# Subtraction of the low parts in the gated experts' split moved from VectorE to GpSimd

## What was changed

GpSimd does the subtraction of `hidden_low` in place of VectorE, with the same operands and the same semaphores, and the planner's assumed cost for it is 1.4 us in place of 0.6. As every engine's order comes from the planner, all orders may change with it.

```diff
--- before.py
+++ after.py
@@ -1505,7 +1505,7 @@
                behind=[("gat_make", lambda i: 12 * (MH * self.routed[i][0] + self.routed[i][1] + 1))])
         st.add("v", "gat_hc", self.weigh, n * NR, 0.66, lambda i: rank(i // NR) + 0.24, closes=lambda i: ("gat_s", i))
         st.add("act", "gat_hh", self.keep_hidden, n * MH, 0.52, of_block(0.245))
-        st.add("v", "gat_hl", self.hidden_low, n * MH, 0.6, of_block(0.246))
+        st.add("pool", "gat_hl", self.hidden_low, n * MH, 1.4, of_block(0.246))
         st.add("pe", "gat_down", self.down, n * MH * TC, 0.33, lambda i: rank(i // (MH * TC)) + 0.25,
                opens=lambda i: ("gat_d", i // (MH * TC), i % TC // 2) if i // TC % MH == 0 and i % 2 == 0 else None)
         st.add("v", "gat_fx", self.update, TC * n, 0.43, of_tile(0.3),
@@ -1701,9 +1701,9 @@
             act.wait_ge(self.s["down"], n - 2)
         act.activation(self.hp[:, n % 3, 0, :], self.hT[:, n % 3, :], ACT.Copy).then_inc(self.s["hh"], 1)
 
-    def hidden_low(self, v, n):
-        v.wait_ge(self.s["hh"], n + 1)
-        v.tensor_tensor(self.hp[:, n % 3, 1, :], self.hT[:, n % 3, :], self.hp[:, n % 3, 0, :], ALU.subtract
+    def hidden_low(self, pool, n):
+        pool.wait_ge(self.s["hh"], n + 1)
+        pool.tensor_tensor(self.hp[:, n % 3, 1, :], self.hT[:, n % 3, :], self.hp[:, n % 3, 0, :], ALU.subtract
                         ).then_inc(self.s["hl"], 1)
 
     def down(self, pe, i):
```

## The computation

```python
x = x + L0_attn(ln(x)); x = x + L0_xattn(ln(x), ctx); x = x + L0_ffn(ln(x))
x = x + L1_attn(ln(x))        # a recurrence over the 1024 tokens: h = tanh(xi[t] + h @ Wh.T + bh)
x = x + L1_xattn(ln(x), ctx)
# L1_ffn
shared_out = silu(xf @ shared_gate_w.T) * (xf @ shared_up_w.T) @ shared_down_w.T
combine = route(xf)           # 4 of 16 experts for each token
h = silu(einsum('sc,ech->esh', xf, gate_w)) * einsum('sc,ech->esh', xf, up_w)
routed = einsum('esh,ehc->sc', h * combine.T[:, :, None], down_w)
x = x + shared_out + routed
```

## Where the time went without the edit

| | before |
|---|---|
| time, median of 3 runs | 1412.26 us (1410.08 to 1412.88) |
| profiled execution, its time | 1410.35 us |
| profiled execution, span | 1408.3 us |
| mean granted clock of TensorE | 0.977 |
| TensorE matmul busy | 1353.7 us (96%) |
| VectorE busy | 849.8 us (60%) |
| ScalarE busy | 630.1 us (45%) |
| GpSimd busy | 39.4 us (3%) |

### Its profile

One profiled execution on the slowest core, in us unless ns is written; L12 is line 12 of the kernel. 1 busy time (PEld: TensorE's weight loads), 2 busy tenths in 40 slices (PEclk: granted clock), 3 DMA queues, 4 the chain that ended last, 5 costly groups with the idle time before them and its releaser, 6 DMA issues.

```text
span 1408.3 us, 48623 instructions
## 1 busy us (share of the span) xinstructions
PE 1353.7 (96%) x19876; PEld 918.5 (65%) x19876; DVE 849.8 (60%) x2678; ACT 630.1 (45%) x2842; POOL 39.4 (3%) x60
## 2 busy tenths in 40 slices
PE   4798979999999999999999999999999999999998
PEld 2455436777756777776577777766667776765654
DVE  6757774268775225979661225758555565447585
ACT  2163304833524784253248876553253435433422
POOL 2000000000000000000000000000000000000000
PEclk9899989999999999999999999989999999989999
DMA  5746100021000002110000003310000200001000
GB/s 139 122 124 128 37 1 3 3 50 16 3 2 3 3 3 34 40 34 3 2 3 3 3 3 108 81 30 2 2 2 3 55 3 3 17 3 39 2 16 15
DMA packets 45471, 40.20 MB, mean 29 GB/s; under 512 B 9723, under 2 KB 44486, under 8 KB 45254
## 3 DMA queue, kind: packets, MB, share of 16 engines
q1 hardware_dynamic: 42662, 35.53, 11.1%
q10 hardware_dynamic: 2592, 1.57, 0.9%
HBM read 25.81 MB, written 10.80 MB: 26 GB/s over the span
## 4 chain that ended last, share of the span: by engine, by line
PE 90%; DVE 5%; DMA 1%; ACT 1%; issue 1%; SPq 0%; DVEq 0%; ACTq 0%
PE b L515 23%; PE b L1654 9%; PE b L534 8%; PE b L1431 6%; PE b L1023 6%; PE b L994 5%; PE b L1722 5%; PE b L939 4%; PE b L696 3%; DVE mx L948 3%; PE b L1300 3%; PE b L1275 2%; PE b L744 2%; PE b L459 2%; PE b L651 2%; PE b L501 1%
## 5 line engine op out<-in xcount | busy, mean ns | idle before, releaser
L515 PEld LDWEIGHTS b<-hp,whp 128*128 128x128 f16 x12276 | 472.1, 96 | 255.1 <-ACT hp L560 168.6
L515 PE MATMUL b<-hp,whp 128*128 128x2 f16 x12276 | 532.5, 165 | 1.0
L566 DVE TENSOR_TENSOR hp<-hist,hp 128x4 f16<-128x4 f32 x1023 | 164.5, 161 | 405.6 <-ACT hist L561 394.9
L560 ACT ACTIVATE hp<-b 128x4 f16<-128x4 f32 x1024 | 178.0, 174 | 442.8 <-PE b L515 430.2
L948 DVE TENSOR_REDUCE mx<-b 128x1 f32<-128x512 f32 (+3 forms) x304 | 189.9, 652 | 0.5 <-PE b L939 0.3
L1008 ACT ACTIVATE vp<-b 128x512 f32<-128x512 f32 x288 | 171.7, 603 | 17.7 <-PE b L997 9.8
L561 ACT ACTIVATE hist<-b 128x4 f32<-128x4 f32 x1024 | 177.2, 173 | 0.0
L534 PE MATMUL b<-whp 128*128 128x512 f16 (+6 forms) x608 | 162.1, 342 | 0.0
L1654 PE MATMUL b<-vp,heads 128*128 128x512 f16 x576 | 160.5, 380 | 0.0
L939 PE MATMUL b<-heads 128*128 128x512 f16 (+3 forms) x384 | 113.1, 333 | 5.8 <-DVE mx L948 2.8
L1431 PE MATMUL b<-we,xT 128*128 128x512 f16 x384 | 106.0, 383 | 0.0
(11 more groups left out here) (220 smaller groups left out, 1620.7 us busy)
## 6 DMA issues: line engine op xcount, KB each, us to landing
x_qs<-qx_scr SPq DMA_DIRECT2D x42, 128.0 KB
qx_scr<-xq_pair SPq DMA_DIRECT2D x16, 256.0 KB, 2.1
heads<-q_scr SPq DMA_DIRECT2D x24, 128.0 KB, 5.0
heads<-k_scr SPq DMA_DIRECT2D x36, 64.0 KB, 2.8
x<-in_x SPq DMA_DIRECT2D x8, 256.0 KB, 6.7
q_scr<-tail SPq DMA_DIRECT2D x8, 256.0 KB, 2.3
k_scr<-tail SPq DMA_DIRECT2D x8, 256.0 KB, 2.3
x_qs<-in_L_ffn_We SPq DMA_DIRECT2D x2, 1024.0 KB, 6.2
```

Source lines behind the costliest of these rows:

```text
L515: return pe.matmul(self.z(t)[:, m], self.w.whp[:, a, k, m * P:(m + 1) * P], self.g.hp16[:, (t - 1) % 2, part, k, :], start=False, stop=Tru ...
L560: act.activation(self.g.hp16[:, t % 2, 0], self.z(t), ACT.Tanh, scale=1 / LIFT).then_inc(self.s["hi_ready"], 1)
```

## On the chip

New time over old: 1.0142, so slower.

| | before | changed |
|---|---|---|
| median, first executions | 1412.57 us of 4 (1410.08 to 1420.15) | 1433.28 us of 4 (1421.31 to 1434.84) |
| ratio, 95% interval | | 1.0142 [1.0104, 1.0180] |
| median, second set, beside new ones of before | 1409.22 us of 7 (1402.49 to 1414.86) | 1426.88 us of 4 (1423.92 to 1429.24) |
| ratio, 95% interval | | 1.0128 [1.0075, 1.0180] |
| profiled execution, time and span | 1410.35 and 1408.3 us | 1433.50 and 1431.8 us |

The change made the kernel 1.3 to 1.4% slower. Both kernels scatter with TensorE's granted clock, which differs from execution to execution (the experiments have the numbers); the ratio does not rest on one execution.

The account below looks back on a forecast made before the run. The prediction took TensorE's stream, 96% busy, as the bound, with VectorE the limit in the last chunk's routing; -2.0 + 0.8 + 0.7 - 1.5 = -2.0 us gave 1410.3 us, range 1401 to 1421.

Parts of the forecast that it names:

- the collision: In the recurrence: GpSimd's long reads hold up VectorE's L566; 26 at 0.4 us, +10 us, about 1422 us; no own chance given.
- GpSimd's subtraction takes 1.2 to 1.6 us: The moved 512-column subtraction: estimated at twice VectorE's time, from GpSimd's two-column power of 0.73 us.
- +0.8 us at the last block: Very last block: its products follow its subtraction with nothing to hide behind, so slower GpSimd adds 0.8 us.
- -2.0 us from relief of the routing in the tail: Last chunk's routing: four subtractions, 2.7 us, leave VectorE, so up to 2.44 us of TensorE's filler goes; counted -2.0 us.
- +0.7 at the first routed block: First routed block of the last chunk: GpSimd's slower subtraction adds 0.7 us.
- -1.5 us from free slots of VectorE in the recurrence: Recurrence: 26 subtractions, 17.7 us, leave gaps between steps, giving VectorE slots for work that feeds TensorE; counted -1.5 us.

## Looking back

### Why the prediction was wrong

**The main cause.** GpSimd's subtraction of two SBUF tiles, 1.16 us long, and VectorE's subtraction L566 of the recurrence, which also reads two SBUF tiles, can't run together. An L566 that begins inside GpSimd's instruction ends just behind it: 0.88 us in place of 0.16 in the one shown by the timeline (GpSimd 1054.00 to 1055.15, L566 1054.29 to 1055.17), up to 1.09 us. This was so for 23 of the 24 that began inside one in the first profiled execution; the other began 0.06 us before its end. L566 stands in the recurrence's chain of 1024 steps, so its delay is the step's delay. In an execution at a mean clock of 0.979 the stretching adds 14.9 us to L566's busy time over the last 295 steps, the recurrence ends 14.3 us later, and the span is 15.1 us longer. When L566 read one of its operands from PSUM (and the low part of the state was left out of the result), with all else as in the changed kernel, its longest was 164 ns and the kernel took 1411.8 us, beside 1409.1 us for the kernel before with the same edit. In that run a TENSOR_TENSOR with one operand in PSUM took 0.43 us inside GpSimd's instruction, as elsewhere, and one with both in SBUF 1.08 us in place of 0.22, so it is the place of the operands that counts. When the subtraction went to GpSimd with the order of everything else on every engine kept, the kernel took 1426.7 us beside 1408.2 us.

The Trainium skill (SBUF — State Buffer, Who interferes with whom) says that a VectorE instruction with two SBUF inputs contends with a GpSimd instruction that reads SBUF, and that one with at most one SBUF input, outside the modes that take both of VectorE's ports, does not. For L566 beside the 512-column subtraction the traces agree: 0.88 us with two SBUF inputs, 0.16 us with one. VectorE's L439, a TENSOR_SCALAR with one SBUF input, was held up too (0.99 us in place of 0.17); in which mode it ran no trace shows. Beside GpSimd's other work, a power of two columns that reads SBUF too, the kernel before shows no such contention: 20 L566 began inside one, and none was longer than 0.197 us.

**Step: the collision was named as the strongest rival, priced at +10 us, and left out of the sum.** This is the step that failed. The forecast's sum went without it, a slower kernel had a chance of 0.31 in all, and the range ended at 1421 us, below the rival's own 1422. The ground was that no row showed a meeting with a long GpSimd operation. The rows could not show one: the only GpSimd work beside the recurrence in the kernel before took two columns. An absent row was read as evidence against the collision. The price was 0.4 us for each of 26 subtractions; measured are 14.9 us over 27 of GpSimd's instructions in the recurrence, 0.55 us each. With the mechanism in the sum the forecast would have been near: at clocks of 0.977 to 0.979 the changed kernel took 1421.3 to 1425.2 us.

**Step: GpSimd's subtraction takes 1.2 to 1.6 us.** Nearly right: 1.16 us undisturbed, and up to 1.60 us where it met VectorE.

**Step: +0.8 us at the last block, as GpSimd is slower there and nothing hides it.** Right. From the last block's subtraction to its products it was 0.80 us and became 1.61 us.

**Step: -2.0 us from relief of the routing in the tail, +0.7 at the first routed block.** The relief did not pay. Four subtractions less on VectorE were to let routing end sooner and so remove dummy products of TensorE. From the first product of the last chunk (L1654) to the turn of its combination (L1625, TensorE's transpose of the routing's result) it was 22.5 us and became 20.4 us, so routing did end 2.1 us sooner by that measure. But TensorE then stood 1.2 us waiting for the last routing step, of whose chain one operation of two SBUF inputs (L1618) had been stretched from 0.68 to 1.53 us beside a GpSimd subtraction of 1.60 us. And the dummy products behind the turn remained, 3.64 us before and 3.34 us after; the traces show that the first routed blocks' weighing and splitting, which real products wait for, still start only behind the turn. At the first routed block the piece of dummy products grew from 2.44 to 2.68 us, less than the 0.7 forecast. From the last step of the recurrence to the end the changed kernel took 136.4 us, the kernel before 135.6. With the last 22 subtractions alone on GpSimd the kernel was slower too, 1415.8 us beside 1408.2 us.

**Step: -1.5 us from free slots of VectorE in the recurrence.** No gain of this size shows. From 1000 us to the end of the recurrence the kernel before had 98 dummy products and the changed kernel 93, so the new order found hardly any more real work for these places. In two profiled executions at about the same clock (0.981 and 0.979) they took 26.7 us in the old order and 25.9 us in the new one. With L566 freed of the collision in both, the changed kernel was 2.7 us above the kernel before, which the intervals do not resolve from zero.

**The clock.** TensorE's mean granted clock differs from execution to execution of one kernel: over 25 executions the kernel before ran from 1403.4 us at a mean of 0.985 to 1419.7 us at 0.970. Three of the changed kernel's first four executions had 0.968 or 0.969 and took 1433 to 1435 us; a second set had 0.972 to 0.979 and took 1424 to 1429 us. At equal clock the change costs some 14 us, so about 6 of the first 20.7 us go with the clock. They may not be luck alone. In the four kernels in which GpSimd does some or all of these subtractions, 14 of 32 executions had 0.973 or less; in the kernel before and in its variant with one operand of L566 in PSUM, 3 of 42. Waits for a stretched L566 are not needed for it: in the two of the four kernels where no L566 or only one was stretched in the profiled execution, it was 9 of 20. What it comes from stays open.

### What to carry to other kernels

Before work moves to GpSimd, list what VectorE runs at the same time, and look at which of its instructions read two SBUF tiles and lie on a chain of steps: each can be held up for the rest of GpSimd's instruction, whatever its own size. Where a short VectorE instruction is the critical one, read one of its two operands from PSUM (0.16 us here, beside GpSimd or not), or keep long GpSimd reads out of that stretch. Look at TENSOR_SCALAR from SBUF to SBUF too, though it has one input: the two-column L439 took 0.99 us in place of 0.17 inside GpSimd's instruction. That GpSimd is idle 97% of the time says nothing about whom its instructions hold up, and that no row shows a conflict says nothing when the kernel has no instruction of the kind that could cause it.

### What was not expected of the hardware

- GpSimd's two-column power (0.69 us in the median, 48 times in the kernel) never stretched L566 in the kernel before, though 20 L566 began inside one (longest 197 ns). How long an instruction of GpSimd lasts does not tell by itself whether it holds VectorE up; the 512-column one does. For which part of its time the power reads SBUF was not measured.
- The hold is by whole instruction and runs in both directions. A four-column L566 waited for the end of a 512-column instruction of GpSimd. After the recurrence the changed kernel's timeline has

```profile
1386.57 0.69 DVE L1616 TENSOR_TENSOR vp<-vp,tie 128x512 f32<-128x512 f32 x1
1386.67 1.60 POOL L1706 TENSOR_TENSOR heads<-tail,heads 128x512 f16<-128x512 f32 x1 [2.24 <-ACT heads L1702]
1387.30 1.53 DVE L1618 TENSOR_TENSOR vp<-vp 128x512 f32<-128x512 f32 x1
```

VectorE's L1616, which reads two SBUF tiles and began first, kept its 0.69 us, and GpSimd's subtraction took 1.60 us in place of 1.16. L1618, which began inside GpSimd's, took 1.53 us in place of 0.68: it ended some 0.55 us behind it.
